# Gate and up weights in f16 with y in two scaled f16 parts, and the second tile's down steps moved into the FFN's steps

**Profile.** The page is one execution under the profiler, slowest core; times in us unless marked ns, Lnnn a source line. Parts: engine busy times, 40 slices in busy tenths (PEclk is TensorE's granted clock), DMA queues, the critical chain, the costliest instruction groups (busy, mean ns, idle before and its releaser), DMA issues.

```text
span 80.4 us, 1940 instructions; the slowest of 8 cores (80.1 to 80.7 us)
## 1 busy us (share of the span) xinstructions
PE 70.7 (88%) x715; PEld 63.8 (79%) x715; DVE 58.0 (72%) x190; ACT 31.9 (40%) x83; POOL 30.7 (38%) x61
## 2 busy tenths in 40 slices
PE   5997699909999998999999997799999999999720
PEld 5996699809999996999999986586877989988510
DVE  0499854798899799825988989835658859965760
ACT  0600042391312903269593260565415243247420
POOL 5199320093748936085540422476006024000000
PEclk9999999996599999999999999999999999999999
DMA  0979999999999999999999967999998300000042
GB/s 5 261 112 259 335 290 340 338 336 324 316 339 345 348 315 345 299 342 350 324 333 335 313 211 131 180 218 273 388 404 346 151 4 8 0 0 0 0 181 80
DMA packets 5497, 19.06 MB, mean 237 GB/s; under 512 B 1256, under 2 KB 1648, under 8 KB 5360
## 3 DMA queue, kind: packets, MB, share of 16 engines
q0 software_dynamic: 2448, 12.91, 50.6%
q1 hardware_dynamic: 2320, 5.20, 23.1%
q10 hardware_dynamic: 720, 0.83, 4.2%
HBM read 16.28 MB, written 0.57 MB: 210 GB/s over the span
## 4 chain that ended last, share of the span: by engine, by line
PE 34%; DVE 32%; DMA 9%; ACT 9%; issue 9%; POOL 2%; ACTq 1%; DVEq 0%; POOLq 0%
PE acc L991 10%; DMA x_in<-x_mix 9%; PE ps_gate L1045 4%; PE ps_up L1045 4%; DVE x_in L615 4%; PE acc L1059 3%; PE ps_misc L1059 3%; DVE w_q L829 3%; POOL ffn_weights L375 2%; ACT w_exp L520 2%; PE acc L968 2%; PE ps_gate L977 2%; DVE w_raw L828 2%; PE ps_misc L968 2%; DVE w_exp L822 2%
## 5 line engine op out<-in xcount | busy, mean ns | idle before, releaser
L375 POOL TENSOR_TENSOR ffn_weights<-x_in,ffn_weights 128x256 fp32r<-128x256 f32 x13 | 11.1, 852 | 17.0 <-ACT ffn_weights L481 17.0
L991 PE MATMUL acc<-ffn_weights 128*128 128x512 f32 x56 | 16.0, 408 | 1.3 <-POOL ffn_weights L375 1.2
L991 PEld LDWEIGHTS acc<-ffn_weights 128*128 128x128 f32 x56 | 9.7, 193 | 3.3 <-issue 2.2
L977 PEld LDWEIGHTS ps_gate<-y_hi,ffn_weights 128*128 128x128 f32 x56 | 8.9, 197 | 3.5 <-DMA ffn_weights<-weights 2.1
L481 ACT ACTIVATE ffn_weights<-x_in 128x256 fp32r<-128x256 f32 x14 | 5.8, 413 | 14.4 <-DVE x_in L615 14.4
L977 PE MATMUL ps_gate<-y_hi,ffn_weights 128*128 128x256 f32 x56 | 9.7, 295 | 1.9 <-DMA ffn_weights<-weights 1.9
L615 DVE SCALAR_TENSOR_TENSOR x_in<-ps_up,param,x_in 128x256 f32<-128x256 f32 x14 | 6.7, 480 | 5.3 <-ACT x_in L477 5.3
L977 PE MATMUL ps_up<-y_hi,ffn_weights 128*128 128x256 f32 x56 | 9.8, 299 | 0.0
L977 PE MATMUL ps_up<-y_lo,ffn_weights 128*128 128x256 f32 x56 | 9.2, 289 | 0.0
L977 PE MATMUL ps_gate<-y_lo,ffn_weights 128*128 128x256 f32 x56 | 9.0, 283 | 0.0
L977 PEld LDWEIGHTS ps_up<-y_hi,ffn_weights 128*128 128x128 f32 x56 | 8.0, 198 | 0.6 <-DVE x_in L615 0.4
(11 more groups left out here) (176 smaller groups left out, 124.9 us busy)
## 6 DMA issues: line engine op xcount, KB each, us to landing
ffn_weights<-weights POOLq DMA_DIRECT2D x13, 768.0 KB, 12.4
toep<-conv_kernel_padded SPq DMA_DIRECT2D x8, 256.5 KB, 5.8
toep<-toep SPq DMA_DIRECT2D x8, 256.0 KB, 3.9
w_raw<-w POOLq DMA_DIRECT2D x1, 1024.0 KB, 11.9
late_in<-late POOLq DMA_DIRECT2D x1, 832.0 KB, 10.5
x_in<-x_mix SPq DMA_DIRECT2D x2, 256.0 KB, 4.9
x_in<-x_mix ACTq DMA_DIRECT2D x2, 256.0 KB, 7.5
ffn_weights<-weights POOLq DMA_DIRECT2D x1, 512.0 KB, 7.7
```

The source lines that it names most:

```text
L375: nc.gpsimd.tensor_tensor(h_lo[:, j, :], act_h[:, j % HBUFS, :], h_hi[:, j, :].bitcast(F32), ALU.subtract).then_inc(s_hlo, 1)
L977: last = M(ps[:, 0:ROWS], w[:, j, k, :], (y_hi, y_lo)[part][:, k, :], start=(part == 0 and k == 0), stop=(part == 1 and k == KT - 1))
L991: last = M(acc[tt][:, :], h[:, j, tile_cols(tt)], down_w[:, j, :], start=(j == 0 and part == 0), stop=(j == NJ - 1 and part == 1))
```

**Timings so far.**

| | before |
|---|---|
| median of 3 runs | 82.66 us (82.53 to 82.83) |
| the profiled execution's own time | 82.98 us |
| its spans, 8 cores | 80.1 to 80.7 us |
| page's core: TensorE products, weight loads | 70.7 us, 63.8 us busy |
| VectorE, ScalarE, GpSimd | 58.0, 31.9, 30.7 us busy |
| transfers | 19.06 MB, mean 237 GB/s |

**Reference program.**

```
# x (64, 32, 512); per batch entry: a condition and a length
y = einsum('bct,bcd->bdt', x, W[condition])              # mix channels
gate, up = y @ (gate_t*gate_s).T, y @ (up_t*up_s).T      # 512 -> 1792; gate_t, up_t, down_t in -1, 0, 1
x = x + (silu(gate) * up) @ (down_t*down_s).T            # 1792 -> 512
K = 2 * Re sum_n Ct[h,n] exp(dtA[h,n] * t)               # a kernel of length 512 per channel
y = (causal_conv(x, K) + x * D) * (t < length)
x = x + fp8(fp8(y / s_in) @ fp8(w / s_w).T ...) * s_out  # fp8 e4m3 rounding of y, w and the product
```

**Modification.** Gate and up weights lie in SBUF as f16, in tensors of their own; the down weights stay f32r and come two steps at a time. y is multiplied by a power of two and split into two f16 parts. That power comes from a bound: ScalarE sums the squares of the mixing weights and of x's four groups, TensorE multiplies these sums, VectorE makes the scale and its inverse from the result, and the inverse goes into the SiLU's and the hidden product's scales. The hidden parts get tensors of their own. The second tile's down steps 0 to 9 run inside FFN steps 4 to 13, steps 10 and 11 before the first tile's last two, 12 ahead of the transposes and 13 behind them. The convolution kernel is built in step 8 instead of step 7.

```diff
+UP_LOADS = [(0, 1), (1, 2), (2, 4), (4, 6), (6, 8), (8, 10), (10, 12), (12, 13), (13, 14)]
+Y_MIN, Y_MAX = 2.0 ** -80, 2.0 ** 100
+Y_SCALE_BITS = 202.0 * 2 ** 23
+INVERSE_BITS = 254.0 * 2 ** 23
...
-        w_all = sb("ffn_weights", [P, NJ, 3, 512], F32R)
-        gate_w, up_w = (w_all[:, :, n, :].rearrange("p j (k f) -> p j k f", k=KT) for n in range(2))
-        down_w = w_all[:, :, 2, :]
-        h_hi, h_lo = (w_all[:, :, 0, n * ROWS:(n + 1) * ROWS] for n in range(2))
+        up_all = sb("gate_up_weights", [P, NJ, 2, 512], F16)
+        gate_w, up_w = (up_all[:, :, n, :].rearrange("p j (k f) -> p j k f", k=KT) for n in range(2))
+        down_w = sb("down_weights", [P, NJ, 512], F32R)
+        h_hi, h_lo = (sb(n, [P, NJ, ROWS], F32R) for n in ("hidden_high", "hidden_low"))
         const = sb("const", [P, sum(CONST_COLS.values())])
         lag_f, pos_f, lag0 = (const[:, columns(CONST_COLS, n)] for n in CONST_COLS)
         param = sb("param", [P, sum(PARAM_COLS.values())])
-        ssm_par, skip, gate_sc, up_sc, scale_in = (param[:, columns(PARAM_COLS, n)] for n in PARAM_COLS)
+        ssm_par, skip, gate_in, up_in, scale_in = (param[:, columns(PARAM_COLS, n)] for n in PARAM_COLS)
+        gate_up_in = param[:, columns(PARAM_COLS, "gate_s").start:columns(PARAM_COLS, "up_s").stop]
...
-        y_hi = sb("y_hi", [P, KT, ROWS], F32R)
-        y_lo = sb("y_lo", [P, KT, ROWS], F32R)
+        y_hi = sb("y_hi", [P, KT, ROWS], F16)
+        y_lo = sb("y_lo", [P, KT, ROWS], F16)
+        x_square, w_square = sb("x_square", [P, G]), sb("w_square", [P, 1])
+        y_bound, y_half, y_scale, y_unscale = (sb(n, [P, 1]) for n in ("y_bound", "y_half", "y_scale", "y_unscale"))
+        ffn_scales = sb("ffn_scales", [P, 2 * NJ])
...
+        squares = x1[:, :, :].rearrange("p a t -> p (a t)").bitcast(BF16).rearrange("p (g t) -> p g t", g=G)
...
-        def groups_of(ps):
-
-            return ps[:, :].rearrange("p (g n) -> p g n", g=G)[:, :, 0:MIX_COLS].rearrange("p g (q b) -> p g q b", b=GB)
-
-        def rows_of_groups(y, k):
-            return y[:, k, :].rearrange("p (q g b) -> p g q b", g=G, b=GB)
-
+        def mixed(ps, g):
+
+            return ps[:, :].rearrange("p (z q g b) -> p g z q b", z=2, q=H, g=G)[:, g, :, :, :]
...
-        LOADED_AHEAD = 8
-
         WARM_START, WARM_CONV = 61, 12
-        BOUND_AT, KERNEL_AT = 4, 7
-        DOWN_BETWEEN, TURN_AT = 6, 12
+        BOUND_AT, KERNEL_AT = 4, 8
+        LAST_IN_LOOP = range(4, 14)
+        DOWN_BETWEEN, TURN_AT = 12, 13
...
-            def load_weights(j):
-
-                pool.dma_start(w_all[:, j, :, :], weights[j, :, :, :]).then_inc(s_w[j], 16)
+            def load_gate_up(n):
+                first, end = UP_LOADS[n]
+                pool.dma_start(up_all[:, first:end, :, :].rearrange("p j n f -> p j (n f)"),
+                               weights[first:end, :, :].rearrange("j p f -> p j f")).then_inc(s_w[n], 16)
+
+            def load_down(n):
+                pool.dma_start(down_w[:, 2 * n:2 * n + 2, :].rearrange("p j f -> p (j f)"), down[n, :, :]).then_inc(s_wd[n], 16)
...
-            pool.dma_start(w_all[:, 0, 0:2, :], weights[0, :, 0:2, :]).then_inc(s_w[0], 16)
-            for j in range(1, LOADED_AHEAD):
-                load_weights(j)
-                if j == 1:
-                    pool.dma_start(w_all[:, 0, 2, :], weights[0, :, 2, :]).then_inc(s_wd, 16)
+            for n in range(5):
+                load_gate_up(n)
+                if n > 0:
+                    load_down(n - 1)
+
             def load_w1():
                 pool.dma_start(w1_raw[:, :, :], w1).then_inc(s_w1l, 16)
 
             def load_late():
                 pool.dma_start(late_in[:, :], late).then_inc(s_late, 16)
 
-            ahead = [lambda j=j: load_weights(j) for j in range(LOADED_AHEAD, NJ)]
-            loads = {0: (ahead[0],), 1: (load_w1,), 2: (ahead[1],), 3: (ahead[2],), 4: (ahead[3],), 5: (ahead[4],), 6: (ahead[5],),
+            loads = {0: (lambda: load_gate_up(5),), 1: (load_w1,), 2: (lambda: load_down(4),), 3: (lambda: load_gate_up(6),),
+                     4: (lambda: load_down(5),), 5: (lambda: load_gate_up(7),), 6: (lambda: load_gate_up(8), lambda: load_down(6)),
                      7: (load_late,)}
...
-                A(act_h[:, j % HBUFS, :], pg[j % 2][:, 0:ROWS], ACT.Silu, scale=gate_sc[:, j:j + 1]).then_inc(s_silu, 1)
+                A(act_h[:, j % HBUFS, :], pg[j % 2][:, 0:ROWS], ACT.Silu, scale=ffn_scales[:, j:j + 1]).then_inc(s_silu, 1)
...
+            act.wait_ge(s_cw, 16)
+            A(abs_xr[:, 0, 0:H * COND], cond_in[:, 0:H * COND], ACT.Square, accum_out=w_square[:, :]).then_inc(s_sq, 1)
+            for g in range(G):
+                act.wait_ge(s_x[g], 16)
+                A(squares[:, g, :], x_in[:, g, :], ACT.Square, accum_out=x_square[:, g:g + 1]).then_inc(s_sq, 1)
+            act.wait_ge(s_ysc, 1)
             for k in range(KT):
                 act.wait_ge(s_mix, k + 1)
-                A(rows_of_groups(y_hi, k), groups_of(mix_banks[k]), ACT.Copy).then_inc(s_yhi, 1)
-
-            work_before = {7: (kernel_out,)}
-            work_before.update({8 + m: (lambda m=m: w1_rounders(m),) for m in range(KT)})
+                A(y_hi[:, k, :], mix_banks[k][:, 0:ROWS], ACT.Copy, scale=y_scale[:, :]).then_inc(s_yhi, 1)
+
+            work_before = {8 + m: (lambda m=m: w1_rounders(m),) for m in range(KT)}
+            work_before[KERNEL_AT] = (kernel_out,) + work_before[KERNEL_AT]
             side_work = {0: (ssm_half_angle, ssm_turns), 3: (channel_bound, ssm_trig), 6: (lambda: w1_scaled(0, 1),),
                          7: (lambda: w1_scaled(1, 3),), 8: (lambda: w1_scaled(3, 4),),
                          12: (lambda: residual_magnitudes(0),), 13: (lambda: residual_magnitudes(1),)}
             act.wait_ge(s_par, 16)
+            act.wait_ge(s_fsc, 1)
...
-                V.scalar_tensor_tensor(act_h[:, j % HBUFS, :], pu[j % 2][:, 0:ROWS], up_sc[:, j:j + 1], act_h[:, j % HBUFS, :],
+                V.scalar_tensor_tensor(act_h[:, j % HBUFS, :], pu[j % 2][:, 0:ROWS], ffn_scales[:, NJ + j:NJ + j + 1], act_h[:, j % HBUFS, :],
...
+            def y_scales():
+
+                dve.wait_ge(s_ybd, 1)
+                step(V.tensor_scalar(y_bound[:, :], pg[1][:, 0:1], Y_MIN, Y_MAX, ALU.max, ALU.min))
+                step(V.tensor_scalar(y_half[:, :].bitcast(I32), y_bound[:, :].bitcast(I32), -0.5, Y_SCALE_BITS, ALU.mult, ALU.add))
+                V.tensor_scalar(y_scale[:, :].bitcast(I32), y_half[:, :].bitcast(I32), EXP_MASK, None, ALU.bitwise_and).then_inc(s_ysc, 1)
+                dve.wait_ge(s_ysc, 1)
+                step(V.tensor_scalar(y_unscale[:, :].bitcast(I32), y_scale[:, :].bitcast(I32), -1.0, INVERSE_BITS, ALU.mult, ALU.add))
+                V.tensor_scalar(ffn_scales[:, :], gate_up_in, y_unscale[:, :], None, ALU.mult).then_inc(s_fsc, 1)
+                dve.wait_ge(s_fsc, 1)
+
             def mixed_low():
                 for k in range(KT):
                     dve.wait_ge(s_yhi, k + 1)
-                    V.tensor_tensor(rows_of_groups(y_lo, k), groups_of(mix_banks[k]),
-                                    rows_of_groups(y_hi, k).bitcast(F32), ALU.subtract).then_inc(s_ylo, 1)
+                    V.scalar_tensor_tensor(y_lo[:, k, :], mix_banks[k][:, 0:ROWS], y_scale[:, :],
+                                           y_hi[:, k, :], ALU.mult, ALU.subtract).then_inc(s_ylo, 1)
...
+            y_scales()
             mixed_low()
             side_work = {0: (ssm_angles, ssm_phases, scale_factors, ssm_step_decay_start), 1: (ssm_step_decay, ssm_output_gain),
                          2: (ssm_reduce,), 3: (ssm_scale, channel_gain), 4: (ssm_factors,), 5: (static_mask,),
-                         7: (kernel_skip, kernel_parts, lambda: w1_exponents(0))}
+                         7: (lambda: w1_exponents(0),)}
             side_work.update({8 + m: (lambda m=m: w1_rounded(m), lambda m=m: w1_exponents(m + 1)) for m in range(KT - 1)})
             side_work[7 + KT] = (lambda: w1_rounded(KT - 1),)
+            side_work[KERNEL_AT] = (kernel_skip, kernel_parts) + side_work[KERNEL_AT]
...
+            def bound_y(g):
+
+                pe.wait_ge(s_sq, g + 2)
+                ins = M(pg[1][:, 0:1], x_square[:, g:g + 1].to_broadcast([P, P]), w_square[:, :], start=(g == 0), stop=(g == G - 1))
+                if g == G - 1:
+                    ins.then_inc(s_ybd, 1)
+
             def mix():
 
                 for g in range(G):
                     pe.wait_ge(s_x[g], 16)
                     pe.wait_ge(s_bd, g + 1)
                     for k in range(KT):
-                        last = M(mix_banks[k][:, g * P:(g + 1) * P], x_in[:, g, k * P:(k + 1) * P], mix_w[:, g, :],
+                        last = M(mixed(mix_banks[k], g), x_in[:, g, k * P:(k + 1) * P], mix_w[:, g, :],
                                  start=True, stop=True)
                         if g == G - 1:
                             last.then_inc(s_mix, 1)
```

(31 more changed lines are left out.)

**Estimate beforehand.** It took data to bound first, then VectorE's work between hidden products, then TensorE and VectorE about level. The later start and convolution kernel, with nothing changed after the transposes, summed to about 1.0 us later: 83.6 us, range 81.8 to 85.2.

**After the run.** The edit cost 6.4% of the run time.

The changed kernel takes 87.97 us median (87.94 to 88.39, 4 runs) against 82.75 us: ratio 1.0639, 95% interval 1.0588 to 1.0689, 5.2 us slower. The forecast was 83.6 us with a range up to 85.2.

The account below looks back on a forecast made before the run.

Parts of the forecast that it names:

- The start: Before the FFN's gate: y's split waits for squares, bound and scale, so the gate starts about 1.6 us later.
- bound products: Behind the mix on TensorE: four products for y's bound add about 0.5 us before the gate.
- three VectorE operations: Behind the bound products: three chained small operations, about 0.2 us each, delay the gate.
- hand-overs: Between engines ahead of the gate: two, counted within the 1.6 us later start, with no size of their own.
- VectorE's chain passes that on, less 0.7 us of its waits: FFN steps 0 to 5: the late start carries through, less some 0.7 us; step 5's product near 34.1.
- The later convolution kernel: Built one step later behind four extra down steps: ready some 4 us later, w1 work behind it.
- TensorE and VectorE about level: After step 5, up to the last down steps at 52.03 us: TensorE and VectorE's w1 rounding about level.
- the first accumulator: After the FFN loop: by TensorE's and by VectorE's work it ends near 57 us, against about 56.
- That idle time costs nothing more unless the clock falls: Ahead of the transposes: the 3.5 us chain has one down step to hide behind, not seven; no further cost.
- The saved 1.8 us: 224 256-column products at 0.109 instead of 0.117 us save 1.8 us, on the path only where TensorE binds.
- The transfers: Weight reads: weights are still read as 32-bit integers, so little relief is expected.
- The ten down steps inside the loop: FFN loop: ten moved steps, 0.47 us each, fill gaps early, but each late step grows by them.

**Why the prediction was wrong.**

It said slower, and it was slower, but by 5.2 us where it forecast 1.0; the range, which ended at 85.2 us, did not hold 87.97.

**The main cause is twofold, of about equal parts.** The changed start alone (f16 and the computed scale, with the old schedule) costs a ratio of 1.0291, the changed schedule alone (in f32r) 1.0305. Together that is 6.0 of the 6.4% measured. In microseconds these are 2.4 and 2.5 of 5.3. The start and the later build of the convolution kernel delay VectorE's last hidden product (59.04 instead of 54.39 us on the core that ended last). From there to the first transposes it is 5.04 to 5.07 us in every kernel that was run, so what delays that product delays the transposes by as much. The rest of the schedule's cost is a fall of TensorE's clock ahead of the transposes.

**The start was put at 1.6 us and cost 2.2 us up to the first gate product and 3.3 us up to the first hidden product** on core 3, which ended last (13.66 against 11.49, 17.59 against 14.25; on the eight cores 1.0 to 2.3 and 1.8 to 3.6 us). Up to the gate product the forecast came near by luck. Behind the mix the chain took 1.65 us: 0.35 us of bound products (forecast 0.5), 0.57 us of three VectorE operations (0.6), 0.25 us of hand-overs (0.5 was left for them), and 0.48 us for the first split of y. The sum did not have the split: before, ScalarE made it while TensorE still mixed. Some 0.4 us more come ahead of that, from the bound products between the mix's groups (its last four products start at 11.40 instead of 10.98 us). Up to the hidden product the missing term is the clock: TensorE, idle for 1.30 us while it waited for the split, came back at half clock on six of the eight cores, where four products took 0.85 us instead of 0.44. With 20 small products put into that gap it stayed at full clock, and from the first gate product to the first hidden product it was 2.86 instead of 3.93 us on this core; the kernel took 87.25 us, 0.7 us less, which the intervals do not fully separate. With a constant scale in place of the computed one the whole delay of the first hidden product was gone (14.16), and the kernel took 85.13 us.

**"VectorE's chain passes that on, less 0.7 us of its waits": it passed on everything.** From the first hidden product to step 5's it took 18.77 us before and 19.10 after. The wait in step 3 for ScalarE, some 0.6 us, was still there; it moved along with the work. In the f16 kernels this stretch is 0.3 us longer than in f32r ones. With the constant scale it shows in two small VectorE operations, one in step 0 (0.43 instead of 0.24 us) and one in step 3 (0.36 instead of 0.19); why they took longer stays open.

**The later convolution kernel was seen, but not what it does to VectorE.** The forecast had the kernel 4 us late with the w1 work behind it, and TensorE and VectorE about level; the first accumulator was to end 1 us later. VectorE began to split the kernel 6.6 us late (44.11 against 37.55), 3.1 us of them the build's own (40.62 with the constant scale), and it began to read the first accumulator 4.6 us late (61.45 against 56.81). The error is in the weighing: the hidden products of steps 9 to 11 are 3.3 us apart before and after, while a step takes TensorE only 2.34 us before and 2.69 after, so VectorE sets the pace there. The build in step 8 gave VectorE an idle time of 2.1 us until step 8's up product, which stands on TensorE behind the kernel's 64 products (1.94 us). From step 5's to the last hidden product it took 22.35 instead of 21.37 us (22.60 in f32r). Put back in step 7, with the down steps left inside the loop, the build let the last hidden product come at 54.37 us (before: 54.39), and the schedule's cost fell from 1.0305 to 1.0164.

**"That idle time costs nothing more unless the clock falls": it fell.** With the down steps gone from behind the loop (before, six of the second tile stood there, not seven) TensorE stands idle 2.3 us ahead of the transposes, and the first convolution takes up to 4.0 us instead of 3.4. On the cores where the clock stays low up to the second transposes 1.4 us are lost (8.05 against 6.64 us from the first transposes to the second convolution). With 36 small products in that gap the new schedule took 83.75 instead of 85.1 us. The prediction named this condition and gave it no price.

**What held.** A 256-column product in f16 takes 0.44/4 = 0.11 us, as the prediction read it from the last product before (1.31/12 = 0.109). The saved 1.8 us are nearly all off the path: with the new schedule, from the first hidden product to the last it is 41.39 us in f16 with a constant scale and 41.37 in f32r. The 0.2 us that f16 gave back in step 8, where VectorE waits for TensorE, is used up by the 0.3 us more of steps 0 to 5. The Trainium skill, page "TensorE: Matmul & The Clock Gate", section "Wait — 56ns, not 53.3ns?", gives the spacing of products as the columns over 2.4 GHz and about 2.5 ns more at full clock, and as the columns over 1.2 GHz at half clock; worked out from these figures, 109 and 213 ns are estimates for 256 columns. The trace agrees with both: 0.44/4 = 0.11 us at the granted clock 1.00 and 0.85/4 = 0.213 us at 0.50. The transfers did not get cheaper either: the packets of the weight queue took 49.6% of core 3's 85.5 us after and 50.5% of its 80.3 us before, though it wrote 9.24 instead of 12.91 MB.

The ten down steps inside the loop therefore filled gaps that cost nothing, and emptied a stretch where their work had kept the clock up. The Trainium skill, page "Perfetto Trace Analysis", section "Optimization Strategies", has it that when TensorE idles for other engines one should "optimize those engines that are blocking the critical path". Here TensorE idled 2.31 us for VectorE ahead of the transposes, and the change had put the scale and the later build in front of VectorE's work.

The account, by the ratios against 82.62 us: start 2.4 us (1.9 in the traced execution of the old schedule in f16, where the clock did not fall in step 0; 84.48 us), schedule 2.5 us, of which the convolution kernel's step 1.2 and the clock around the first convolution 1.4 (each taken back alone; they make 2.6). Start and schedule leave 0.4 of 5.3 us, inside the intervals. On core 3 of the traced execution the parts can be read directly: 2.17 us up to the first gate product, 1.17 from there to the first hidden product (about 1.07 of them the clock), 0.33 up to step 5, 0.98 up to the last hidden product, 0.46 from the first transposes to the second convolution; with 0.1 in the rest they make the 5.2 us by which its span grew. The f16 kernel with constant scale and the old schedule was not run; that it would be level with before is argued from the times of the other kernels only.

**What to carry to other kernels.**

Look for a distance between two instructions that is the same in every variant, as the 5.05 us from the last hidden product to the transposes here: what the variants change between them is off the path, and the cause of a delay lies ahead of it or behind it. A scale that has to be known before data can be split turns an overlapped evacuation into a row of hand-overs, and that row, at the start, was passed on whole here. Before work is pulled out of a stretch in which an engine waits, ask whether that work kept TensorE's clock up; cheap products in the gap gave back 1.4 us here.

**What was not expected of the hardware.**

The clock fell after short idle times. TensorE was idle for 1.30 us behind the mix on every core, and step 0 ran at 0.50 in part on six; on these TensorE had also waited 0.81 to 1.83 us for x within the mix. On cores 1 and 5, where the wait for x had been 0.52 and 0.42 us, the clock stayed full through step 0 and the first hidden product came at 16.35 and 16.30 us. With the old schedule the same 1.30 us followed waits of at most 0.52 us, and the clock stayed full on all eight cores; that the earlier wait decides was not tried. Ahead of the transposes 2.3 us of idle time had the same effect. How long the clock stayed low differed by core: the first convolution took 3.58 us on core 0 and 4.02 on core 6 of the changed kernel. The core that ended last was not the worst of them: core 3 lost 0.46 us there and had the late start, while core 1 lost 1.5 us and ended 0.5 us sooner.

A fall off the path cost nothing: with the constant scale TensorE waited 2.8 us for the weights of step 2 on cores 3 and 4, the stretch from 18 to 20 us then had the clock 0.50 on core 3 and 1.00 on core 4, and step 2's hidden product came 9.04 and 9.05 us after step 0's.

Transfers that cast 32-bit integers to f16 kept their queue as busy as those that cast them to f32r: 49.6 against 50.5% of the span for 9.24 against 12.91 MB written. What was read from memory stayed at 16.28 MB; that the reading sets the time is argued only, as the queue's packets also rose from 2448 to 3232.
